# Three activation buffers in place of two, and every third load on another queue, in an eight-core transformer layer

## What was changed

The tile buffers of the first and second loop (`xt`) become three, and so do those of the third loop (`xf`). In the third loop the block with index 1 modulo 3 is loaded by GpSimd's queue, the others by the sync queue. A buffer of the third loop is waited for by the token of `xn`, three rounds back, where it was that of `k1`, two rounds back. The two `k1` buffers and their semaphores keep their order.

```diff
--- before.py
+++ after.py
@@ -415,7 +415,7 @@
             apply_absolute_value=True).then_inc(s_pf.h, 1), (s_pf, 1)))
 
     ph1 = es.enter_context(ExitStack())
-    xt_buf = [_sb(ph1, nc, f"xt{i}", [128, C]) for i in range(2)]
+    xt_buf = [_sb(ph1, nc, f"xt{i}", [128, C]) for i in range(3)]
     sum_g = _sb(ph1, nc, "sum_g", [128, NVT])
     sq_g = _sb(ph1, nc, "sq_g", [128, NVT])
     m_g = _sb(ph1, nc, "m_g", [128, NVT])
@@ -429,10 +429,10 @@
     v(lambda e: e.memset(sum_g[:], 0.0))
     tok_z = vtok(lambda e: e.memset(sq_g[:], 0.0))
     wait("scalar", s_v, tok_z)
-    s_xt = [mksem("s_xt0"), mksem("s_xt1")]
-    buf_free = [0, 0]
+    s_xt = [mksem(f"s_xt{i}") for i in range(3)]
+    buf_free = [0, 0, 0]
     for i in range(NVT):
-        bi = i % 2
+        bi = i % 3
         wait("sync", s_a, buf_free[bi])
         sdma(xt_buf[bi][:], dram["x_tm"][128 * i:128 * (i + 1), :], sem=s_xt[bi])
         wait("scalar", s_xt[bi], s_xt[bi].v)
@@ -468,7 +468,7 @@
     wait("scalar", s_v, tok_rs)
     for j in range(QT):
         i = NVT - QT + j
-        bi = j % 2
+        bi = j % 3
         wait("sync", s_a, buf_free[bi])
         sdma(xt_buf[bi][:], dram["x_tm"][128 * i:128 * (i + 1), :], sem=s_xt[bi])
         wait("scalar", s_xt[bi], s_xt[bi].v)
@@ -544,7 +544,7 @@
 
     fence()
     ph2 = es.enter_context(ExitStack())
-    xf_buf = [_sb(ph2, nc, f"xf{i}", [128, VIRT]) for i in range(2)]
+    xf_buf = [_sb(ph2, nc, f"xf{i}", [128, VIRT]) for i in range(3)]
     xn_tmp = _sb(ph2, nc, "xn_tmp", [128, VIRT])
     xnf_loc = _sb(ph2, nc, "xnf_loc", [128, TL])
     sx_rep = _sb(ph2, nc, "sx_rep", [128, TL])
@@ -559,16 +559,17 @@
             sx_rep[:, o:o + 512], pb[6].ps[:, 0:512]))
     wait("vector", s_a, tok_rep_ev)
     wait("vector", s_a, tok_sxr)
-    s_xf = [mksem("s_xf0"), mksem("s_xf1")]
+    s_xf = [mksem(f"s_xf{i}") for i in range(3)]
     s_sk = [mksem("s_sk0"), mksem("s_sk1")]
     tok_xn = [0] * NCH
     tok_k1 = [0] * NCH
     k1_spill_tok = [0] * NCH
     for cdx in range(NCH):
-        bi = cdx % 2
-        if cdx >= 2:
-            wait("sync", s_v, tok_k1[cdx - 2])
-        sdma(xf_buf[bi][:], dram["x_fm"][128 * cdx:128 * (cdx + 1), :], sem=s_xf[bi])
+        bi = cdx % 3
+        qdma, qeng = (sdma, "sync") if bi != 1 else (gdma, "gpsimd")
+        if cdx >= 3:
+            wait(qeng, s_v, tok_xn[cdx - 3])
+        qdma(xf_buf[bi][:], dram["x_fm"][128 * cdx:128 * (cdx + 1), :], sem=s_xf[bi])
         wait("vector", s_xf[bi], s_xf[bi].v)
         v(lambda e, b=bi: e.tensor_tensor(xn_tmp[:], xf_buf[b][:], m_rep[:],
                                           op=ALU.subtract))
@@ -580,13 +581,14 @@
         vbar()
         v(lambda e: e.tensor_tensor(k1q[:], xnf_loc[:], sx_rep[:], op=ALU.mult))
         vbar()
+        sk = cdx % 2
         if cdx >= 2:
-            wait("vector", s_sk[bi], k1_spill_tok[cdx - 2])
-        tok_k1[cdx] = vtok(lambda e, c=cdx % 2: e.tensor_scalar(
+            wait("vector", s_sk[sk], k1_spill_tok[cdx - 2])
+        tok_k1[cdx] = vtok(lambda e, c=sk: e.tensor_scalar(
             k1[c][:], k1q[:], -128.0, 127.0, ALU.max, ALU.min))
         wait("gpsimd", s_v, tok_k1[cdx])
         k1_spill_tok[cdx] = gdma(scr["k1"][128 * cdx:128 * (cdx + 1), :],
-                                 k1[cdx % 2][:], sem=s_sk[bi])
+                                 k1[sk][:], sem=s_sk[sk])
         drain_bg(4)
     tok_xn_all = tok_xn[-1]
     tok_k1spill = (s_sk[0].v, s_sk[1].v)
```

## What the kernel has to compute

```python
def _quant_weight(w):
    scale = jnp.clip(jnp.mean(jnp.abs(w)), EPS, None)
    return jnp.clip(jnp.round(w / scale), -1.0, 1.0) * scale
def _quant_act(x):
    scale = 127.0 / jnp.clip(jnp.max(jnp.abs(x), axis=-1, keepdims=True), EPS, None)
    return jnp.clip(jnp.round(x * scale), -128.0, 127.0) / scale
def bitlinear(x, w):
    return jnp.einsum('btc,oc->bto', _quant_act(x), _quant_weight(w))
def ffn(x, w_gate_up, w_down):
    a, b = jnp.split(bitlinear(x, w_gate_up), 2, axis=-1)
    return bitlinear(_silu(a) * b, w_down)

x = L0_attn_h                      # (4, 2048, 2048) f32
xn = _layernorm(x, axis=-1)        # the stage that the change touches
x = x + _L0_attn_ref(xn, ...) + _L0_ffn_ref(xn, L0_ffn_w_gate_up, L0_ffn_w_down)
```

## The kernel as it stood

| | |
|---|---|
| time, median of 3 runs | 6828.24 us (6822.84 to 6834.41) |
| profiled execution, its own time | 6845.95 us |
| its span on the slowest core | 6844.4 us (all cores: 6789.3 to 6844.4) |
| busy: PE, DVE, ACT, POOL | 3112.4, 2458.9, 981.0, 289.0 us |
| first load of the first loop issued | 42.7 us after the start |
| last pass of the first loop starts | 177.1 us |
| first and last `xn_tmp` of the third loop start | 265.6 and 544.2 us |
| background load `pp<-wgu`, issue to landing, median of the whole run | 7.0 us |

### Profiler output for the unedited kernel

One profiled execution on the slowest core, in us unless ns is written; L12 is line 12 of the kernel. 1 busy time (PEld: TensorE's weight loads), 2 busy tenths in 40 slices (PEclk: granted clock), 3 DMA queues, 4 the chain that ended last, 5 costly groups with the idle time before them and its releaser, 6 DMA issues.

```text
span 6844.4 us, 40032 instructions; the slowest of 8 cores (6789.3 to 6844.4 us)
## 1 busy us (share of the span) xinstructions
PE 3112.4 (45%) x11500; PEld 1154.0 (17%) x11500; DVE 2458.9 (36%) x3167; ACT 981.0 (14%) x2137; POOL 289.0 (4%) x494
## 2 busy tenths in 40 slices
PE   0102333532232322323234799677776742255666
PEld 0000000210000000000011344233333311122222
DVE  2453555223323333333334100344344421144444
ACT  4100111012222222222222000000000022200000
POOL 0000000100000000000001000100000000000000
PEclk9997555555555555555557899888998965577776
DMA  6433000311101011010149533544334321123222
GB/s 193 148 138 86 12 19 0 81 59 49 43 31 49 31 43 46 34 43 31 49 121 262 144 83 72 166 147 154 123 132 151 123 74 68 68 94 118 108 97 100
DMA packets 113552, 614.73 MB, mean 90 GB/s; under 512 B 17764, under 2 KB 19868, under 8 KB 51260
## 3 DMA queue, kind: packets, MB, share of 16 engines
q0 software_dynamic: 61552, 382.47, 18.3%
q1 hardware_dynamic: 33356, 196.13, 8.2%
q10 hardware_dynamic: 18432, 33.56, 1.3%
HBM read 617.32 MB, written 50.33 MB: 98 GB/s over the span
## 4 chain that ended last, share of the span: by engine, by line
PE 42%; DVE 25%; ACT 11%; DMA 11%; issue 8%; DVEq 1%; POOL 1%; ACTq 0%; SPq 0%; POOLq 0%
PE pb L1249 12%; PE pb L1447 7%; PE pb L1087 6%; DVE ppcol L413 4%; DMA pp<-wd 3%; DMA pp<-wgu 3%; ACT exsb L980 2%; ACT usb L977 2%; PE pb L988 2%; PE pbt L1372 2%; DMA wdf<-wd 2%; PE pb L991 2%; DVE rrow_sb L661 2%; DVE exsb L983 2%; DVE drow L1002 2%
## 5 line engine op out<-in xcount | busy, mean ns | idle before, releaser
L1249 PE MATMUL pb<-wgut,k1r 128*128 128x512 bf16 x4096 | 919.2, 388 | 313.8 <-DVE wgut L1234 293.8
L1447 PE MATMUL pb<-k2a,wdt 128*128 128x512 bf16 x1024 | 420.4, 411 | 320.5 <-DVE wdt L1437 320.5
L413 DVE TENSOR_REDUCE ppcol<-pp 128x1 f32<-128x2048 f32 x192 | 433.9, 2280 | 316.1 <-DMA pp<-wd 185.7
L1249 PEld LDWEIGHTS pb<-wgut,k1r 128*128 128x128 bf16 x4096 | 405.4, 99 | 827.3 <-issue 368.7
L1087 PE MATMUL pb<-it,wosb 128*128 128x512 bf16 x2048 | 443.8, 380 | 51.3 <-DMA wosb<-wo 51.3
L1447 PE MATMUL pb<-k2b,wdt 128*128 128x512 bf16 x1024 | 419.5, 410 | 0.0
L983 DVE TENSOR_TENSOR exsb<-exsb,msw_s 128x512 bf16<-128x512 bf16 x256 | 108.8, 425 | 857.0 <-ACT exsb L980 857.0
L988 PE MATMUL pb<-exsb,onesb 128*1 128x512 bf16 x256 | 149.6, 584 | 546.3 <-DVE exsb L983 546.3
L927 PE MATMUL pbt<-identb,pn 128*128 128x128 bf16 x128 | 34.0, 266 | 715.7 <-DVE pn L921 715.7
L1272 DVE SCALAR_TENSOR_TENSOR hst<-pb,r1col,ast 128x512 f32<-128x512 f32 x128 | 96.1, 751 | 605.0 <-PE pb L1249 559.0
L1372 PE MATMUL pbt<-identb,k2tm 128*128 128x128 bf16 x512 | 136.0, 266 | 348.8 <-ACT k2a L1376 121.6
(11 more groups left out here) (233 smaller groups left out, 3831.9 us busy)
## 6 DMA issues: line engine op xcount, KB each, us to landing
pp<-wgu POOLq DMA_DIRECT2D x128, 1024.0 KB, 7.0
pp<-wd POOLq DMA_DIRECT2D x64, 1024.0 KB, 7.5
wguf<-wgu SPq DMA_DIRECT2D x64, 1024.0 KB, 8.2
wguf<-wgu POOLq DMA_DIRECT2D x64, 1024.0 KB, 8.7
wdf<-wd SPq DMA_DIRECT2D x43, 1024.0 KB, 9.2
wosb<-wo POOLq DMA_DIRECT2D x16, 2048.0 KB, 13.0
h_spill<-hst ACTq DMA_DIRECT2D x128, 256.0 KB, 2.5
xt<-x_tm SPq DMA_DIRECT2D x28, 1024.0 KB, 7.0
```

The source lines that it names most:

```text
L413: bg.append(("vector", lambda e, b=bi, cix=idx: e.reduce_sum(ppcol[:, cix:cix + 1], pp_buf[b][:], axis=AX.X, apply_absolute_value=True).th ...
L1249: st=(cc == 0), sp=(cc == NCH - 1): e.matmul(bkk.ps[:, 0:512], k1r[c][:, 128 * tt:128 * (tt + 1)], wgu_t[p][:, 512 * c:512 * (c + 1)], sta ...
L1447: e.matmul(bkth[th].ps[:, 0:512], wd_t[fb][:, 128 * fl:128 * (fl + 1)], s[:], start=st, stop=sp))
```

## Measured

The kernel needs nearly the same time, 0.42% less.

The changed kernel takes 6810.56 us (median of 36 runs), the one before 6832.18 us (37 runs). The ratio is 0.9958, 95% interval 0.9939 to 0.9976, so 29 us less (16 to 42). The ratio is taken over the executions in which no die ran at a lower clock than the other, so it is not the quotient of the two medians, which differ by 21.6 us. The prediction was 6804 us, 24 us less.

What follows compares the result with a forecast made beforehand. Three successive loops near the start, whose gains go straight to the end, were taken as held by tile loads near DMA bandwidth, then the background load: -19 - 7 + 2 = -24 us, 6804 us, range 6787 to 6823.

Steps and rivals of the forecast that it cites:

- First loop: 20 tiles near the start: a third buffer removes load waits as far as bandwidth allows, DMA 0.85 busy; 19 us less.
- Second loop: 8 tiles after the first loop: 9.7 us of load waits, ScalarE and VectorE passes leave room; 7 us less.
- Third loop: 16 rounds before the projections, waiting for the background load: a third buffer hides nothing; net 2 us more.
- The two terms of the sum: Third loop: earlier sync loads save about 1 us in ten rounds, 10 less; GpSimd loads cost 2.5 us in five, 12 more.
- The strongest way to the other side: Third loop: five GpSimd loads served wholly after the background load, about 6 us each, 30 in all; time 6845 us.

## Afterwards

### Why the prediction was right, and which terms were off

The kernel got 29 us faster (ratio 0.9958, interval 0.9939 to 0.9976), and the main cause is the third tile buffer in the first two loops. With that buffer alone put into the kernel before, the first loop took 111.3 us instead of 124.0 and the second 39.7 instead of 43.8, as in the full change (111.6 and 39.5), and the loops behind started their last round 18.5 us earlier, of 21.9 us with the full change. The whole time fell by 13.7 us in that run (ratio 0.998, interval 0.9962 to 0.9998).

**First loop: 19 us forecast, 12.4 measured.** The mechanism was right: with two buffers a tile load has only one tile's work, 4.8 us, to hide behind, and ScalarE waits for it. The size was off. The forecast let the whole loop, taken as 130 us, shrink in proportion to the DMA share, from 0.85 to full. That share was read from 90 us on. The loop starts at 49 us, and the kernel before has, on its slowest core (stretch, length, busy time of PE, PEld, DVE, ACT, POOL, TensorE clock, DMA share, GB/s):
```profile
50.00:85.00 35.00, 0.00 (x0) 0.00 (x0) 5.66 (x10) 16.93 (x18) 1.06 (x2) 1.00 0.97 267
85.00:160.00 75.00, 0.00 (x0) 0.00 (x0) 18.02 (x33) 50.03 (x51) 3.17 (x6) 1.00 0.83 253
```
In the first 35 us, when the first tile loads and the first three background loads share the engines, the share was 0.97 already, and there was next to nothing to win. ScalarE's waits show it, summed for each core and then in the median of the cores: those before the second to sixth tile were 13.9 us and stayed at 12.6, those before the fourteen tiles behind them fell from 16.1 to 4.6. A fourth buffer gave 110.7 us, inside the scatter of three. That bandwidth shared with the background loads is what holds the loop was shown by moving all but three of these loads out: the loop fell to 103.7 us with three buffers and to 106.6 with two. So the third tile buffer is worth 12.4 us beside the background loads and 2.9 us, no more than scatter, with most of them gone. It pays because the background loads stretch the tile loads. Two further runs with the same first loop took 112.8 and 115.4 us, and the kernel before was traced once, so the 12.4 is known to some 4 us.

**Second loop: 7 us forecast, 4.3 measured.** The forecast took most of the 9.7 us of load waits on the slowest core as time to be won, and those waits did fall by 7.0 us, to 2.7. But a tile that does not wait for its load waits 2.6 us for VectorE's row maximum of the tile before it, and these waits rose from 13.0 to 15.6 us, one more of them. The two load waits of before were 9.7 us together; only what they exceeded 2.6 us by, 4.5 us, could be won. After the change ScalarE and VectorE alternate at 4.6 us a tile, and with most background loads gone the loop takes 39.4 us with two buffers as with three: 43.8 us had no more than 4.4 us to give.

**Third loop: 2 us more forecast, 5.4 us less measured.** That the background load, and not the activation load, held this loop was right, and so was the claim that a third buffer hides nothing there: with two buffers and an earlier release token the loop took 257.6 us, with three buffers on the same queue 259.0. The two terms of the sum came out like this, in the median of the cores. In the five rounds whose load went through GpSimd VectorE's wait rose from 7.4 to 9.8 us, 2.5 us a round as forecast, 12 us in all. In the ten other rounds the forecast let the waits fall by 1 us each, 10 us in all, because a load that starts earlier collides less with the background load; they fell by about 17 us. That cause gave only 5 of them, in four rounds: with the activation load issued 4.4 us ahead the background load landed in 6.7 us, and in 8.2 with 1.0 us between them. The other 11 us came in five rounds in which no activation load is issued near the background load, which then lands in 5.9 us (the last round had none before the change either). These five rounds exist because GpSimd's load shares its own round with a sync load; the forecast did not see that. The whole of it is small: the code of before took 277.1, 274.6 and 277.7 us in three traces and the changed code 271.8, 274.7 and 273.4, so the gain is nearer 3 us than 5.4, and of the other sign than forecast.

**The strongest way to the other side**, five loads served wholly after the background load, at 6 us each, did not come, but its seed is there: with those five loads back on the sync queue the loop took 259.0 us instead of 271.8. The change gives away some 13 us of what its own token change wins. The time of 6845 us that was given for this way does not follow from the forecast's terms either: with a first loop that gains only 10 us, -10 - 7 - 10 + 30 is 3 us more, 6831 us. The Trainium skill says in DMA: Bandwidth & Descriptors, Issuing engines are not separate DMA queues, that transfers started by different engines run on the same 16 DMA engines, and that using several saves issue time only. The trace agrees: nothing was won by the second queue, 271.8 us against 259.0, and the load lost its head start, since GpSimd issued it 0.5 us behind the background load.

**The sum.** Two terms too large by 9 us in all and one too small by 7 cancel: 24 us forecast, 22 in the traces up to the last round, 29 (16 to 42) in the runs. That the sum came so near is luck. Behind the three loops the traces show 6276.5 and 6270.4 us in the median, no clear difference, so here what the loops won was not lost again. Whether a larger win arrives whole is not shown: in the two runs with a third loop of 259.0 and 257.6 us the last round started 30 and 32 us earlier than before the change, and the whole time fell by 17 us (6 more to 41 less) and 26 us (4 to 49 less).

**The limit of the rate.** The HBM Reference of the Trainium skill, Specifications (TRN2), gives about 358 GB/s for a core whose partner streams too. The kernel with four tile buffers shows 310 GB/s at a DMA share of 0.99 on its slowest core, with all eight cores loading; whether HBM or the DMA engines set that, no run here shows.

### What to carry to other kernels

Size a ring of buffers by how long a load takes beside everything else that loads at that time, not by its time alone: here one more buffer was worth 12.4 us with background loads and 2.9 us with most of them gone, and neither the latter nor the next buffer gave anything beyond the scatter. Before a wait is counted as time to be won, look at what the engine would wait for without it, and take the DMA share of each stretch of a loop by itself. Both made the forecast too large here. Before a load is moved to another engine's queue, look at what stands ahead of it in that engine's program; a prefetch issued behind a late wait is no prefetch. Where the wait in a loop belongs to a transfer that is used at once, the others help it by starting earlier, and an earlier release token does that without another buffer.

### What the runs showed of the hardware

With four tile loads allowed in flight beside the background loads the DMA engines were 0.99 busy and moved 310 GB/s, and a 1 MB load took 13.8 us to land in the median, against 5.2 us with two in flight and hardly any background load (slowest cores). In the third loop, at a mean DMA share of only 0.4, a 1 MB background load still took 8.2 us when a 1.25 MB load was issued 1.0 us before it, 6.7 to 7.1 us when that load was issued 4.4 us before it, 7.8 us when a second such load followed it by 0.5 us, and 5.9 us when there was none near it (medians over the rounds of all cores): a low mean share says nothing about a collision in the few microseconds that count.
